# Attention: mask products next to the scores, values products side by side, and an output copy moved ahead on ScalarE

### Which function is being tuned?

```python
def local_attention(q, k, v):            # 8 heads of 64, windows of 64 tokens
    ...
    sim = jnp.einsum('bhwid,bhwjd->bhwij', bq, bk)      # scores
    ...
    sim = jnp.where(mask, -jnp.finfo(sim.dtype).max, sim)
    attn = jax.nn.softmax(sim, axis=-1)
    out = jnp.einsum('bhwij,bhwjd->bhwid', attn, bv)    # values
...
q = l2norm(q) * qs                       # the inverse norm
k = l2norm(k) * ksc
q, k = rotary_xpos(q, k)
o = local_attention(q, k, v)
x = x + o @ wo                           # output
h = shift_token(x)
mu = h.mean(-1, keepdims=True)           # MLP norm: centring, variance
var = h.var(-1, keepdims=True)
h = (h - mu) / jnp.sqrt(var + 1e-05) * lg + lb
h = h @ w1 + b1                          # hidden
a, g = jnp.split(h, 2, axis=-1)
h = a * jax.nn.gelu(g, approximate=False)
x = x + h @ w2 + b2                      # MLP output
```

### What does the change do?

On TensorE, `masks` moves from ahead of the values and the square sum to just ahead of `scores`. In the steps called `filled` (from group 2 on `hp` 1 and 3, and `hp` 2 from step 6 on) the second half of `values` moves from behind the scores to just behind the first half. On ScalarE, at `hp` 0 from group 2 on, `evacuate_out` moves ahead of `inverse_norm`.

```diff
@@ TensorE, loop over the steps of ffn
                     if s >= 4:
                         transpose_out(s - 4, n - 4, s)
-                    if s >= 2:
-                        masks(s - 2, n - 2)
+                    filled = g >= 2 and hp in (1, 3) or hp == 2 and s >= 6
                     if s >= 3:
                         values(s - 3, n - 3, 0)
+                    if filled:
+                        values(s - 3, n - 3, 1)
                     if s < STEPS:
                         square_sum(s, n)
                     if s == 1:
                         first_variance(norm0, 1)
                     if s >= 2:
+                        masks(s - 2, n - 2)
                         scores(s - 2, n - 2)
                     if hp == 0 and g >= 2:
                         mlp_norm(g - 2, s)
                     elif s in (4, 5):
                         first_norm(s - 2, s)
-                    elif s >= 3:
+                    elif s >= 3 and not filled:
                         values(s - 3, n - 3, 1)
@@ ScalarE, the same loop
                     if s < STEPS:
                         square(n)
                         copy_out(s, n)
+                        if hp == 0 and g >= 2:
+                            evacuate_out(s - 4, n - 4)
                         inverse_norm(n)
                     elif run:
                         act.wait_ge(ss_mm, n)
@@
-                    if s >= 4:
+                    if s >= 4 and not (hp == 0 and g >= 2 and s < STEPS):
                         evacuate_out(s - 4, n - 4)
```

### Where does the old version spend its time?

How to read it: one execution, slowest core, us unless ns; L and a number is a source line. 1 busy time by engine, 2 the same in 40 slices (tenths; PEclk the granted TensorE clock), 3 DMA queues, 4 the chain that set the end, 5 groups by cost and what they waited for, 6 DMA issues and landing times.

```text
span 1203.1 us, 25908 instructions
## 1 busy us (share of the span) xinstructions
PE 1023.2 (85%) x9070; PEld 634.0 (53%) x9070; DVE 720.7 (60%) x1625; ACT 687.8 (57%) x1301; POOL 524.8 (44%) x405
## 2 busy tenths in 40 slices
PE   3789999999998876799999999999729978755995
PEld 1345555555555354355555555555319964324995
DVE  0568677777766653577677676777654422555441
ACT  2566675685583562676575576564516646723661
POOL 2655456545532532544434444441354540253451
PEclk9889999999999977999999999999859989856998
DMA  9895434444434600544434434341412230011223
GB/s 345 253 285 163 94 84 107 97 117 107 105 77 97 70 2 2 124 107 107 106 82 109 97 95 101 89 107 42 166 49 60 66 103 23 18 35 48 65 66 121
DMA packets 88511, 120.02 MB, mean 100 GB/s; under 512 B 20064, under 2 KB 72032, under 8 KB 87488
## 3 DMA queue, kind: packets, MB, share of 16 engines
q1 hardware_dynamic: 81824, 96.30, 33.4%
q0 software_dynamic: 6272, 20.44, 4.6%
q10 hardware_dynamic: 288, 1.63, 0.3%
HBM read 62.66 MB, written 22.11 MB: 70 GB/s over the span
## 4 chain that ended last, share of the span: by engine, by line
PE 61%; ACT 16%; issue 9%; DVE 6%; DMA 4%; POOL 2%; SPq 1%; DVEq 0%; ACTq 0%; POOLq 0%
PE banks L942 6%; PE banks L952 6%; PE banks L591 6%; PE banks L662 5%; PE banks L676 5%; PE banks L751 3%; PE banks L620 3%; PE banks L637 3%; ACT arena L1187 3%; PE banks L669 3%; PE banks L721 2%; POOL moe_rows L2009 2%; PE banks L726 2%; DMA arena<-arena 2%; ACT arena L1197 2%
## 5 line engine op out<-in xcount | busy, mean ns | idle before, releaser
L2037 POOL TENSOR_TENSOR arena<-arena 128x1024 f32<-128x1024 f32 x64 | 150.8, 2356 | 338.0 <-DVE arena L1640 334.3
L2026 POOL TENSOR_TENSOR arena<-arena 128x1024 f32<-128x1024 f32 x64 | 150.7, 2355 | 42.1 <-ACT arena L1187 42.1
L1179 ACT ACTIVATE arena<-banks,arena 128x512 f32<-128x512 f32 x128 | 80.5, 679 | 95.1 <-PE banks L669 94.7
L591 PE MATMUL banks<-arena 128*128 128x512 f32 x256 | 126.4, 618 | 6.7 <-DVE arena L1559 5.9
L1632 DVE TENSOR_REDUCE arena<-banks 128x4 f32<-128x512 f32 x128 | 82.5, 686 | 80.9 <-PE banks L620 80.1
L2016 POOL DMA_INDIRECT moe_outs<-arena x78 | 82.1, 1053 | 99.5 <-DVE arena L1878 91.4
L1382 ACT ACTIVATE arena<-banks,arena 128x128 f32<-128x128 f32 x312 | 89.0, 369 | 58.4 <-PE banks L942 58.1
L2009 POOL DMA_INDIRECT moe_rows<-arena x64 | 63.3, 990 | 118.6 <-DVE arena L1613 101.0
L1640 DVE TENSOR_TENSOR arena<-arena 128x1024 f32<-128x1024 f32 x64 | 78.1, 1220 | 28.0 <-DMA arena<-arena 28.0
L952 PE MATMUL banks<-arena 128*128 x624 | 87.4, 284 | 4.5 <-ACT arena L1382 3.8
L1192 ACT ACTIVATE arena<-banks 128x1024 f32<-128x1024 f32 x64 | 65.6, 1025 | 44.4 <-PE banks L591 43.5
(11 more groups left out here) (221 smaller groups left out, 1931.6 us busy)
## 6 DMA issues: line engine op xcount, KB each, us to landing
arena<-arena SPq DMA_DIRECT2D x256, 128.0 KB, 3.8
arena<-rstd SPq DMA_DIRECT2D x128, 256.0 KB, 4.2
moe_rows<-arena POOLq DMA_DIRECT2D x12, 903.0 KB, 6.2
arena<-moe_rows SPq DMA_DIRECT2D x78, 64.5 KB
arena<-in_rot SPq DMA_DIRECT2D x4, 1024.0 KB, 11.4
arena<-in_mw SPq DMA_DIRECT2D x2, 2048.0 KB, 10.9
arena<-moe_outs SPq DMA_DIRECT2D x16, 256.0 KB, 4.7
arena<-ssm_a SPq DMA_DIRECT2D x4, 512.0 KB, 5.9
```

Source lines behind the costliest of these rows:

```text
L591: mm(bank[k], w_qkv[d][:, w0:w0 + P], src, start=True, stop=True).then_inc(proj, 1)
L2026: nc.gpsimd.tensor_tensor(TA[:, n % 2], RAW, ROTV[:, :, 0, c * C:(c + 1) * C], ALU.mult).then_inc(cos_done, 1)
L2037: nc.gpsimd.tensor_tensor(TA[:, n % 2], TA[:, n % 2], TB, ALU.add).then_inc(rot_sum, 1)
```

### What were the times without the change?

| what | value |
|---|---|
| time, median of three runs | 1206.1 us |
| the three runs | 1204.74, 1206.1 and 1282.53 us |
| span of the profiled execution | 1203.1 us |
| TensorE (PE) busy | 1023.2 us, 85% of the span |
| weight loads (PEld) busy | 634.0 us, 53% |
| VectorE (DVE) busy | 720.7 us, 60% |
| ScalarE (ACT) busy | 687.8 us, 57% |
| GpSimd (POOL) busy | 524.8 us, 44% |
| mean granted TensorE clock | 0.930 of full speed |
| TensorE's share of the chain that ended last | 61% |
| ScalarE's share of that chain | 16% |
| from 248.10 to 281.00 us: PE busy | 32.54 of 32.90 us, clock 1.00 |

### Faster or slower?

The edit saved 1.7% of the run time.

The changed kernel took 1186.9 us (median of four runs, 1183.43 to 1189.19), where the kernel before took 1208.48 us beside it (median of four, 1204.74 to 1282.53). The ratio is 0.9833 with a 95% interval of 0.9802 to 0.9864, so 1.7% less, or 16 to 24 us. One run of the kernel before, 1282.53 us, was disturbed; it is not in the ratio, but it does raise that median from 1206.1. The profiled execution has a span of 1187.3 us against 1203.1; three more executions of the changed kernel had spans of 1181.6, 1187.4 and 1182.9 us.

The account below looks back on a forecast made before the run. The prediction took TensorE to bound the kernel in the 64 attention steps. From 1206 us it took 9.7 us of waits and about 10 us of shape changes, together 19.7, less 4 us deducted: 1190 us, between 1180 and 1203.

Parts of the forecast that it names:

- The wait: In twelve hp 0 steps TensorE idles before centring product L683 for the output copy; nearly all of 9.7 us returns.
- The price of a change of tile shape: Inside TensorE, sixteen 65-column products show 0.69 us where 0.48 was due; each change of tile shape estimated at 0.15 us.
- The steps with the V projection: In fourteen steps the output copy holds the second V product, leaving a saving of about 0.2 us each.
- The steps with the MLP output: Twelve steps save both changes of tile shape and a short wait, 0.35 us each.
- The steps with the hidden products: In twelve steps TensorE waits for the gelu anyway, so nothing comes back.
- The 26 steps in which only the masks moved: These steps save one change of tile shape, with masks next to scores, 0.13 us each.
- The deduction of 4 us for chains of VectorE and ScalarE that become the limit: 4 us taken off the summed gain of 19.7 us, for VectorE and ScalarE chains that then become the limit.
- The way to the other side: In 38 steps scores end some 0.25 us later and VectorE's chain sets the step; first gain lost too, about 1215 us.

### Why was the prediction right?

The forecast was 1190 us, between 1180 and 1203, and most likely no more than 2% faster; measured were 1186.9 us, 1.7% less. The change works through two things: ScalarE's output copy ahead of the inverse norm takes a wait away from TensorE in twelve steps (with that alone the kernel took 1198.81 us against 1206.34, ratio 0.9925), and the new order of the products saves two changes of tile shape in each step that has all of it (alone 1194.82 us, ratio 0.9911). In the steps 8 to 30 of the two runs of `ffn`, 46 steps in all and below called steady, the copy alone saved 10.1 us, the order alone 6.8 and both together 16.7, so the two are independent.

- The wait. I took all of the 9.7 us of idle time ahead of the twelve centring products to come back, because ScalarE could copy right behind the copies of queries and keys. Right: those steps went from 9.38 to 8.56 us, 12 x 0.82 = 9.8 us, and the wait is gone from the profile. Of the 0.85 us by which the centring product starts earlier, all but 0.03 stayed in the step; the delayed inverse norm cost no more than that.
- The price of a change of tile shape. I estimated 0.15 us from the excess of sixteen products over the time of their columns. The size is right: from a step's first projection to its V projection, five orders of the same products, with 4, 5, 6, 6 and 9 changes, took 5.12, 5.28, 5.43, 5.43 and 5.89 us, or 0.154 us for each change. The reading behind it was partly luck: the 0.69 us that the row of the sixteen value products shows has a modelled end, its excess over 0.48 was 0.21, and I gave no reason for going down to 0.15. Starts give it: sixteen products take 0.62 us and 32 side by side 1.08, so sixteen more cost 0.46 and 0.16 is left. The Trainium skill, TensorEngine Tiling (Array Packing), section Key Properties, says that a switch of the tiling mode drains TensorE while another tile of the same mode does not. The runs show the cost and not the drain itself, and agree as far as that goes: two halves of the values in different banks follow each other at 1.08 us for both, and only with a group of another shape between them does the stretch grow, by 0.31 us for two more changes.
- The steps with the V projection. I allowed 0.2 us of 0.31, since I thought the output copy would hold the second V product. Mis-sized: they gained 0.31 us, all of it. In the changed kernel the eight V products last from 213.47 to 217.16, 3.69 us, as long as before the change; the copy ended at 213.90, just when the second of them was due. The wait that I feared is real but needs a later copy: with the masks put back ahead of the values, so that the square sum and the copy come 0.34 us later, the V products took 3.77 us.
- The steps with the MLP output. I allowed 0.35 us for two changes and a short wait. Near enough: they gained 0.37 us in the first run of `ffn` and 0.26 in the second.
- The steps with the hidden products. I allowed nothing, because TensorE waits for the gelu. Right: they stayed at 12.64 / 12.42 us, and the wait for the gelu rose from 2.8 to 7.1 us, 0.36 us a step. ScalarE is the limit there, as its rows in the changed kernel show:

```profile
239.45 0.49 ACT L1332 ACTIVATE arena<-arena 128x256 f32<-128x256 f32 x1
...
244.57 1.28 ACT L1215 ACT_TABLE_LOAD   x1
245.87 0.69 ACT L1215 ACTIVATE arena<-banks,arena 128x512 f32<-128x512 f32 x1
```

  It has no gap of more than 0.05 us between 239.45 and 246.56, table load for the gelu included, so hidden products that start earlier on TensorE change nothing.
- The 26 steps in which only the masks moved (twelve at hp 0 and fourteen among the first eight of each run of `ffn`, of which four have no masks yet). I counted 0.13 us each, 3.4 us, for the change of shape between masks and scores. This step of the prediction failed in the twelve at hp 0: with TensorE's order alone they stayed at 9.38 us, and with the copy alone they took 8.53, less than the 8.56 with both. The masks had stood where TensorE would otherwise wait for ScalarE's squares: at hp 0 of the changed kernel the sixteen value products ahead of the square sum last 0.81 us instead of 0.62. For the other fourteen the runs settle nothing. With the masks moved and the values left apart in every step, the step with the V projection took 10.03 us, against 10.00 before and 9.70 with both moved: the values' first half then lasts 0.81 us instead of 0.62, until the squares are there. Only where the second half of the values fills that place does moving the masks pay.
- The deduction of 4 us for chains of VectorE and ScalarE that become the limit. It was not borne out: the ratio makes the gain 16 to 24 us, where the sum was 19.7 without the deduction and 15.7 with it. My terms for the 46 steady steps alone, 9.7 + 10 x 0.35 + 12 x 0.2 + 12 x 0.13, come to 17.2 us, and 16.7 were measured: the 1.3 us that the V projection steps gained beyond my term nearly made up for the 1.6 us that the masks at hp 0 did not bring. That the errors cancelled is luck.
- The way to the other side, that scores ending later would delay VectorE's maxima and subtractions, did not cost anything. In the steps with adjacent values the scores do end later, 5.12 to 5.17 us into the step where it was 4.81 to 4.94 (the 0.25 us that I had), but at least 3.7 us of other products (V projection, hidden or MLP output) follow before TensorE needs VectorE's results. Its wait for them, ahead of the transposes L669, is 4.2 us in all in the page of either kernel.

What stays open is the first 100 us. The first eight steps of the first run of `ffn` took 85.64 us before, 87.32 with the copy alone, 82.62 with TensorE's order alone, 83.68 with the masks moved but not the values, 86.01 with the masks between the halves of the values, and 87.09 in the changed kernel, in one execution each. Most of this is scatter between executions and not the change's. The output copy moves only from step 8 on, so up to there the kernel before and the one with the copy alone are one program, and so are the changed kernel and the one with the order alone; the first two differ by 1.7 us and the other two by 4.5. The step lengths show where: in some executions TensorE waited some 2.4 us there for a late output copy, ran at a lower clock for some us around it, and the step took 4 us longer. It was step 4 in the kernel before (14.28 us, where the changed kernel took 10.11) and with the copy alone (14.59), and step 7 in the changed kernel (14.04, before 10.02); with the order alone it was none. The ratio allows 16 to 24 us for the whole change and the steady steps give 16.7; whether the change gains or loses anything in the first 100 us, single executions don't settle.

### What carries over to other kernels?

Put products of one tile shape side by side, and count the changes of shape in a step: on average each cost 0.154 us here, and in the busy time it looks like work. Before moving a short group out of a place, ask what it covers there; the masks had covered a wait for squares, and moved alone they gained nothing. On an in-order engine, put the instruction that the bottleneck waits for next ahead of one whose result is needed a step later: here it alone made the kernel 0.75% faster, of 1.7% in all, for three lines of code.

### What did the runs show of the hardware?

- A change of tile shape costs TensorE about 0.154 us at a granted clock of 1.00, and the profile shows it as busy time, not as a wait: in the 46 steady steps TensorE's busy time fell from 492.5 us to 480.4 with the same products, and to 481.0 with their order changed alone.
- In the first 100 us the granted clock fell around some waits of TensorE. In the changed kernel TensorE waited 2.39 us for the output copy (ScalarE's copies of queries and keys ahead of it had waited 1.81 us for a DMA), and the eight products behind that took 5.24 us to the next group (95.17 to 100.41), where the same products of the kernel before took 98.96 - 95.41 = 3.55:

```profile
95.17 5.40 PE L676 MATMUL banks<-arena 128*128 128x512 f32 x8 [2.39 <-ACT arena L1199]
100.41 1.03 PE L669 MATMUL banks<-arena 128*128 128x128 f32 x8
```

```profile
95.00:95.50 0.50, 0.33 (x1) 0.30 (x2) 0.50 (x2) 0.50 (x4) 0.50 (x1) 1.00 0.00 0
96.00:99.00 3.00, 3.00 (x4) 1.08 (x4) 0.56 (x2) 0.13 (x1) 2.21 (x2) 0.50 1.04 247
```

  The granted clock (third number from the end) was still 1.00 when the products began, 0.50 (1.2 GHz) from 96 to 99 us, and 1.00 again from 99.5. In the kernel before the same happened earlier: TensorE waited 2.38 us up to 63.48, and the clock was 0.50 from 63 to 69. Such a step lost 4 us in these executions, and is one reason why single spans scatter by some 5 us.
